# One small GpSimd add after every indirect write of a graph network kernel

### What does this kernel compute?

```python
edge_index = jnp.stack([src, dst])
x = _layernorm(x + _L0_gnn_ref(x, src, dst, ...))       # mean of x[src] at dst, then @ W.T + b
x = _layernorm(x + _L1_gnn_ref(x, edge_index, edge_type_4, ...))
#   x1     = relu(mean(x[src]) @ Wl + x @ Wr + b)       sage1
#   x_sage = relu(mean(x1[src]) @ Wl + x1 @ Wr + b)     sage2
#   h      = x_sage @ W                                 two heads of 256
#   e      = leaky_relu(al_src[src] + al_dst[dst])      attention terms
#   alpha  = softmax of e over the edges of one dst     attention softmax
#   x_gat  = relu(mean over heads of sum(alpha * h[src]) + b)
#   x_rgcn = per edge type mean of x_gat[src] @ Wrel[type] + x_gat @ Wroot + b
#   fused  = concat(x_sage, x_gat, x_rgcn) @ fusion_W + fusion_b, rows to unit length
x = _layernorm(x + _L2_gnn_ref(x, edge_index, edge_attr_2, ...))
#   h    = concat(x[src], x[dst], edge_attr) @ W1 + b1, batch norm over edges, relu
#   out  = segment_sum(h @ W2 + b2, src) / (count + 1) + x
x = _layernorm(x + _L3_gnn_ref(x, edge_index, edge_type_8, edge_weight, ...))
```

### Which lines change?

After each indirect write of a record or a last edge, GpSimd adds a 1x1 integer tile to itself. Each add counts up one semaphore, and each waits until the add before it has counted. The next indirect write follows without a wait of its own for the add. The tiles `carrier` and `ones_i` exist already: the same add stands in a loop of the third layer.

```diff
@@ place_records
         pool.indirect_dma_start(m.t_rec, bass.IndirectOffsetOnAxis(ap=m.position[:, t0 + n:t0 + n + 1], axis=0), records[:, n, :],
                                 None).then_inc(placed[batch % 2], 16)
+        m.between(pool)
@@ Records.write
             pool.indirect_dma_start(self.m.t_rec, bass.IndirectOffsetOnAxis(ap=self.m.position[:, self.t0 + n:self.t0 + n + 1], axis=0),
                                     self.rows[:, n, :], None).then_inc(self.placed[batch % 2], 16)
+            self.m.between(pool)
@@ attention_terms
                 pool.indirect_dma_start(m.t_last, bass.IndirectOffsetOnAxis(ap=m.last_edge[0:rows, j:j + 1], axis=0), table[0:rows, j, :],
                                         None).then_inc(placed, 16)
+                m.between(pool)
@@
 class Memory:
-    pass
+    adds = 0
+
+    def between(self, pool):
+
+        if self.adds:
+            pool.wait_ge(self.added, self.adds)
+        pool.tensor_tensor(self.carrier[:], self.ones_i[:], self.ones_i[:], ALU.add).then_inc(self.added, 1)
+        self.adds += 1
@@ gnn_blocks
         m.edge = EdgeSemaphores(sem)
+        m.added = sem("small_added")
```

### What does the profiler show before the change?

The page is one execution under the profiler, slowest core; times in us unless marked ns, Lnnn a source line. Parts: engine busy times, 40 slices in busy tenths (PEclk is TensorE's granted clock), DMA queues, the critical chain, the costliest instruction groups (busy, mean ns, idle before and its releaser), DMA issues. The chain is left out here.

```text
span 11291.9 us, 135050 instructions
## 1 busy us (share of the span) xinstructions
PE 5780.6 (51%) x30105; PEld 4841.3 (43%) x30105; DVE 4723.1 (42%) x16306; ACT 1133.8 (10%) x2570; POOL 6814.7 (60%) x7484
## 2 busy tenths in 40 slices
PE   5555333334555544291777764344355556963333
PEld 4555323334554422161777733333244445833332
DVE  6666333333444401185666623333311213833334
ACT  0000000000000001180000000000122223820000
POOL 5666666665666654507666646666566665836665
PEclk6666555556666666555999975555666667975555
DMA  2111121112333311001666621111356655531111
GB/s 77 45 45 45 24 58 46 46 46 76 90 90 90 88 36 48 1 7 49 186 186 186 185 90 46 46 45 46 70 154 158 159 153 143 159 112 46 46 46 47
DMA packets 666146, 935.82 MB, mean 83 GB/s; under 512 B 276164, under 2 KB 445164, under 8 KB 665500
## 3 DMA queue, kind: packets, MB, share of 16 engines
q0 software_dynamic: 271328, 605.65, 20.2%
q1 hardware_dynamic: 295136, 324.43, 9.4%
q10 hardware_dynamic: 99548, 4.42, 0.7%
HBM read 790.93 MB, written 143.03 MB: 83 GB/s over the span
## 5 line engine op out<-in xcount | busy, mean ns | idle before, releaser
L556 PE MATMUL sage_windows<-sage_hot,sage_message 128*128 128x128 f32 x4992 | 1082.9, 394 | 1345.2 <-DVE sage_hot L388 595.5
L556 PE MATMUL block_windows<-block_hot,block_message 128*128 128x128 f32 x3328 | 943.1, 417 | 1292.2 <-DVE third_acc L476 429.6
L556 PEld LDWEIGHTS sage_windows<-sage_hot,sage_message 128*128 128x128 f32 x4992 | 972.9, 293 | 1455.5 <-issue 805.3
L556 PEld LDWEIGHTS block_windows<-block_hot,block_message 128*128 128x128 f32 x3328 | 762.0, 300 | 1419.7 <-issue 805.4
L1988 POOL DMA_INDIRECT eh_message<-t_q,all_position x880 | 833.2, 947 | 521.4 <-issue 243.4
L374 POOL DMA_INDIRECT block_message<-t_rel,all_src x832 | 790.2, 950 | 573.5 <-issue 210.4
L476 DVE TENSOR_TENSOR first_acc<-first_acc,sage_windows 128x128 f32 (+1 forms) x1664 | 590.9, 355 | 1179.0 <-remote 634.5
L374 POOL DMA_INDIRECT rgcn_message<-t_rel,all_src x832 | 789.6, 949 | 475.8 <-issue 204.0
L374 POOL DMA_INDIRECT gat_message<-t_h,all_src x832 | 790.3, 950 | 461.4 <-remote 202.8
L556 PE MATMUL gat_windows<-gat_hot,gat_message 128*128 128x128 f32 x6656 | 900.8, 292 | 327.9 <-issue 216.5
L374 POOL DMA_INDIRECT sage_message<-t_s,all_src x832 | 789.8, 949 | 460.4 <-issue 196.0
(11 more groups left out here) (429 smaller groups left out, 10362.0 us busy)
## 6 DMA issues: line engine op xcount, KB each, us to landing
eh_window<-t_p SPq DMA_DIRECT2D x880, 64.0 KB
t_hidden<-eh_hidden SPq DMA_DIRECT2D x110, 512.0 KB
sc_rows<-t_hidden SPq DMA_DIRECT2D x110, 512.0 KB, 3.5
eh_low_rows<-t_low SPq DMA_DIRECT2D x110, 256.0 KB
t_rel<-n_h SPq DMA_DIRECT2D x49, 512.0 KB, 2.6
eh_message<-t_q,all_position POOLq DMA_INDIRECT x880
block_message<-in_x,all_src POOLq DMA_INDIRECT x832
sage_message<-t_x,all_src POOLq DMA_INDIRECT x832
```

Source lines behind the costliest of these rows:

```text
L556: last = nc.tensor.matmul(ps[k][:, b, :], message[u][:, f:f + P], hot[:, u, j * P:(j + 1) * P], start=(j == 0), stop=(j == heads - 1))
```

### How long did it take before?

| what | us |
|---|---|
| median of three runs (9335.77 to 9339.21) | 9337.53 |
| span of the profiled execution | 11291.9 |
| GpSimd busy in it (7484 instructions) | 6814.7 |
| TensorE busy | 5780.6 |
| VectorE busy | 4723.1 |
| ScalarE busy | 1133.8 |

### What did the forecast say?

The prediction took stages to last nearly the sum of their indirect writes and own work; saving 430 plus 100 to 200 us, 530 to 630 by the profile's clock, about 500 timed, gave 8840 us, range 8620 to 9520.

### Did it help?

Change in run time: +0.79%.

The kernel became slower by 0.8%: 9412.67 us, the median of four runs (9410.33 to 9413.04), against 9338.37 us before (9335.77 to 9339.62). The ratio is 1.0079, with a 95% interval of 1.0067 to 1.0092. The time lies inside the range named ahead (8620 to 9520 us), but the case forecast as the likeliest, faster by about 500 us, did not come.

The account below looks back on a forecast made before the run.

Parts of the forecast that it names:

- the case forecast as the likeliest: Whole kernel: the adds let signals through between writes, about 500 us of a timed run saved; chance 0.57 for faster.
- back-to-back indirect writes keep the signals of other engines from getting through: Stages with indirect writes: ScalarE and VectorE idle 10.61 and 76.84 us for events while GpSimd's writes follow 0.30 us apart.
- The 530 to 630 us of the sum: Gain by the profile's clock: 430 us in `after_sage2` and `attention_terms`, 100 to 200 us in the smaller places.
- scaled the gain down by a fifth: Whole kernel: the profiled execution is a fifth longer, so 530 to 630 us become about 500 us of a timed run.
- The 347 and 193 us of other work: Stretches behind the writes: 347 us with 2509 TensorE matmuls in `attention_terms`, 193 us with 566 in `after_sage2`.
- A stage takes the longer of its two parts: If signals get through: `after_sage2` about 258 us in place of 416, `attention_terms` 384 in place of 654.
- The price of an add: GpSimd, each write: 0.18 us plus 0.30 us issue gap, from 1.27 to about 1.75 us at most, or some 1.6.
- The way to the other side: Signals already get through, or the add doesn't help; 881 adds lengthen stages by some 150 us, to 9490; slower chance 0.36.

### Why the prediction went wrong

**Main cause.** The kernel became 74 us slower because GpSimd's chain of indirect writes sets the end of the dense stages, and each add makes a step of that chain longer. In a second trace of the kernel before, as long as a timed run, a write mostly follows the one before it after 1.275 us, and in the trace after the change after 1.35 us; 881 times that 0.08 us is 70 us. Stage by stage the two traces differ by 75.7 us, and the timed runs by 74: 0.07 to 0.10 us a write in six stages and 0.18 in the attention softmax. A second add after each write took the period to 1.62 us and the time from 9412.7 to 9654.3 us, 0.27 us a write again. With the adds kept in the two attention stages alone the kernel took 9378.2 us, 38 more than before, and those two stages grew by 39.7 us in its trace. With all the adds, but each waiting only for the add sixteen before it, the kernel took 9412.5 us: the price is the add's own run and not the wait.

**The step that failed: that back-to-back indirect writes keep the signals of other engines from getting through.** "Signals seem to get through only rarely while indirect writes follow one another" was read from a single profiled execution that took 11291.9 us where the timed ones took 9338. A second profile of the same kernel spans 9340.2 us: the writes are as close together, 1.275 us, and TensorE does 2704 matmuls beside the attention writes where the first trace had 104. What looked like the cost of back-to-back writes belonged to that one execution. It was slow away from the writes as well: the first layer's 832 gathers, all ahead of the first write, took 1204.6 us in it and 1049.2 in the second trace, and the gather passes make up 1226 of the 1952 us between the two. In a timed run the stages overlap with their writes already, and there was nothing for the add to win. The 530 to 630 us of the sum were never in the timed runs.

**The warning was in the numbers ahead of the change.** The prediction scaled the gain down by a fifth, as if the profiled execution were a timed one stretched evenly. GpSimd's own rows say otherwise. The page before has 4992 + 880 gathers of 0.95 us and 881 writes of 0.97 us, with 0.30 us of issue behind each in the timelines: 5872 x 1.25 + 881 x 1.275 = 8463 us. That is 91% of the 9338 us of a timed run, and leaves 875 us for all the stretches in which GpSimd has no such work. One stretch of the third layer without any, from 9501 to 10034 us of that trace, takes 533 of them. The 347 and 193 us of other work that the first trace put behind the writes don't fit into the remaining 342 us, so in a timed run most of it had to lie beside the writes. The same trace also had GpSimd itself waiting before the gathers of the six layer passes, away from the writes, for events of other engines that the profile does not place: 819 us in 598 waits. So late signals were not a mark of the writes there either.

**"A stage takes the longer of its two parts."** The prediction gave this as what the add would bring, but timed runs of the kernel before worked in that way already: in the second trace `attention_terms` ended with its writes, some 27 us after the last of the other engines.

**The price of an add was put too high.** The prediction took 0.18 us for the add plus another 0.30 us gap, at most 1.75 us a write and 1.6 as the likely figure; 1.35 was measured in most places. The add does not come with a gap of its own: the 0.30 us between two writes become 0.03 ahead of the add and 0.16 behind it, so about 0.11 of its 0.18 us lie where GpSimd stood idle. The write itself goes from 0.97 to 0.99. The first add is cheap for that reason, and the second costs the full 0.27. The Trainium skill, "Perfetto Trace Analysis", section "GPSIMD Engine Instruction", advises to time GpSimd by the start-to-start spacing of consecutive instructions and not by the reported duration; these runs agree, since an add reported as 0.18 us cost 0.08 once and 0.27 the second time.

**The way to the other side held, at half its size.** It said that signals get through already in timed runs and that the adds lengthen stages that end with their writes, by some 150 us. The mechanism is what happened; the term that was off is the price of an add, 0.2 to 0.48 us in the prediction and 0.08 us on average here. The 150 us do not follow from those prices either, as 881 x 0.2 is already 176. That the time lies in the stated range is owed to this second way, to which the range was stretched, and not to the mechanism on which the forecast was built.

**What stays open.** Why one profiled execution had late signals isn't known. In the five others of this study, with and without adds, no engine's wait is put down to an event that the profile does not place. Whether the add would help such an execution wasn't tried, as no other came.

### What carries over to other kernels?

Set a profiled execution's span beside the timed runs first. If it is much longer, don't scale it: profile the kernel once more, look whether the odd waits also stand where their supposed cause is absent, and add up each engine's own start-to-start periods from its rows to see whether the timed run has room for the waits that the trace shows. An instruction put between two others of a queue is priced by the growth of the period, which a gap may partly swallow for the first one and not for the second. And where an otherwise idle engine has been dealt work to fill stages of other engines, look at who comes last at each stage's end before adding to it.

### What did the runs show of the hardware that was not expected?

**A one-element add can wait for VectorE.** In the softmax stage an add took 0.277 us on average, and 0.190 in `attention_terms`. Busy time of the adds alone in these two stages, in the profile after (length, busy time, clock, DMA share, GB/s):

```profile
3631.00:4030.00 399.00, 54.77 (x289) 0.50 0.04 6
4033.00:4211.10 178.10, 29.61 (x107) 0.50 0.06 16
```

The timeline of the softmax stage shows how:

```profile
4044.11 2.02 DVE L1307 TENSOR_TENSOR_SCAN softmax_work<-softmax_same,softmax_pair 128x896 f32<-128x896 f32 x1
4044.91 0.18 POOL L2546 TENSOR_TENSOR all_carrier<-all_ones_i 1x1 int32<-1x1 int32 x1
...
4046.18 0.63 DVE L1491 TENSOR_SCALAR softmax_pair<-softmax_kind_of 128x896 f32<-128x896 f32 x1
4046.26 0.58 POOL L2546 TENSOR_TENSOR all_carrier<-all_ones_i 1x1 int32<-1x1 int32 x1
```

The add that begins beside this scan takes its 0.18 us; the one that begins 0.08 us into a VectorE operation of 0.63 us ends at 4046.84 us, 0.03 us after it. This explains the dearer softmax stage: 0.277 us for an add, less the 0.11 us that lie where GpSimd stood idle, is 0.17, and a write costs 0.18 us more there with its add, where in `attention_terms` it costs 0.07 more.

The difference goes with what VectorE reads. `softmax_same`, the mask that the scan above reads, lies in PSUM; all 22 adds that begin beside a scan with it took 0.18 us. The two that begin beside a scan that reads `softmax_gate` and another tile, both in SBUF, took 1.15 and 1.22 us. The second of them began at 4112.17 us, 0.79 us into a scan of about 1.97 us, and ended 0.04 us after it.

The Trainium skill, "SBUF — State Buffer", section "SBUF: two separate sides", describes a port pair that VectorE and GpSimd share as an exclusive lock: a GpSimd operation, or a VectorE operation that is in a two-port mode or reads two inputs from SBUF, keeps it for the whole instruction if it begins first, and the other waits. The adds beside the scans agree with that; no run here changed the operands to test it.

**Signals can be late throughout one execution.** In the first profiled execution of the kernel before, steps of ScalarE and VectorE beside the writes of `after_sage2` came 11.2 us apart, and it took 21% longer than a timed run, while GpSimd's own writes kept their 1.275 us. The gather passes, too, were longer by 151 to 246 us each than in the second trace.
